# Projecting a tile of nodes two steps ahead, inside a pass over neighbour rows

## The edit

In tile step i the projection's parts move as follows. Turning and multiplying are done for tile i + 2 instead of i + 1, on steps 6 and 8 of TensorE's stream (they were on 2 and 4). VectorE takes the products of tile i + 1, made in the tile step before, on steps 1 and 3 (they were on 5 and 7), and the rest of its chain moves up: square on 5, reduce on 7, the scale on 11 and 13. `fill` for tile i + 2 stands on step 5. ScalarE copies on step 7 and takes the root on step 9 (they were on 3 and 13). Before the pass, two tiles are turned and multiplied instead of one. The last three tiles' steps are unrolled, and so is one more body of the outer loop. No arithmetic, no buffer and no size changes.

```diff
--- before.py
+++ after.py
@@ -760,9 +760,11 @@
             n = eng.value_load(c.loops[0:1, 0:1], min_val=FLOOR - 1, max_val=MAX_ITERS)
             for q in range(Q):
                 body(0, q, q // 4, True)
-            with eng.Fori(0, T // 2 - 1) as j:
+            with eng.Fori(0, T // 2 - 2) as j:
                 for q in range(Q):
                     body(j + 1, q, j * 2 + 2 + q // 4, False)
+            for q in range(Q):
+                body(T // 2 - 1, q, T - 3 + q // 4, False)
             for q in range(Q):
                 body(T // 2, q, T - 1 if q < 4 else None, False)
             with eng.Fori(T // 2, n) as j:
@@ -770,12 +772,13 @@
                     body(j + 1, q, None, False, False)
 
         def beside_loops(eng, body):
-            with eng.Fori(0, T // 2) as j:
+            with eng.Fori(0, T // 2 - 1) as j:
                 for side in range(2):
                     for u in range(2 * H0):
                         body(j * 2 + side, u, side)
-            for u in range(2 * H0):
-                body(T - 1, u, 0)
+            for i in range(T - 3, T):
+                for u in range(2 * H0):
+                    body(i, u, i % 2)
 
         @block.sync
         def _(sp):
@@ -913,7 +916,9 @@
         v.reciprocal(self.mv[:, :, 1], self.sd[:]).then_inc(self.set_up, 1)
         ve.wait_ge(self.set_up, 2)
         self.fill(ve, 0)
-        for u in range(5, 16, 2):
+        ve.wait_ge(self.turned, 1)
+        self.fill(ve, 1)
+        for u in range(1, 16, 2):
             self.dve(ve, 0, 0, u, used)
 
     def fill(self, ve, k):
@@ -929,29 +934,27 @@
             ve.wait_ge(self.chain, base + n)
 
         if u == 1:
-            ve.wait_ge(self.turned, k)
-            self.fill(ve, k)
-        elif u == 5:
             ve.wait_ge(self.product, k + 1)
             v.tensor_tensor(tile(g.own, k), self.ps_a[:, 0:D], g.bias1[:], ALU.add).then_inc(self.own, 1)
+        elif u == 3:
             if not (isinstance(k, int) and k == 0):
                 ve.wait_ge(used, k * H0)
             v.tensor_tensor(self.v1[:, side, :].rearrange("p (h e) -> p h e", h=H0)[:, :, 0:HD],
                             self.ps_a[:, D:2 * D].rearrange("p (h e) -> p h e", h=H0),
                             g.bias_qkv[:, 2 * D:3 * D].rearrange("p (h e) -> p h e", h=H0), ALU.add).then_inc(self.valued, 1)
-        elif u == 7:
             v.tensor_tensor(tile(g.qk, k), self.ps_b[:], g.bias_qkv[:, 0:2 * D], ALU.add).then_inc(self.added, 1)
-        elif u == 9:
+        elif u == 5:
             ve.wait_ge(self.added, k + 1)
             lk(1, v.tensor_tensor(self.sq[:], tile(g.qk, k), tile(g.qk, k), ALU.mult))
-        elif u == 11:
+        elif u == 7:
             lk(2, v.tensor_reduce(self.ss[:], self.sq[:].rearrange("p (h d) -> p h d", d=HD), AX, ALU.add))
             v.tensor_tensor(self.ss[:], self.ss[:], self.pre[:], ALU.mult).then_inc(self.summed, 1)
-        elif u == 15:
+        elif u == 11:
             ve.wait_ge(self.rooted, k + 1)
             lk(3, v.tensor_scalar(self.ss[:], self.ss[:], NORM_EPS, None, ALU.max))
             lk(4, v.reciprocal(self.ss[:], self.ss[:]))
             lk(5, v.tensor_tensor(self.ss[:], self.ss[:], g.post[:], ALU.mult))
+        elif u == 13:
             qk = tile(g.qk, k).rearrange("p (h d) -> p h d", d=HD)
             v.tensor_tensor(qk, qk, bcast(self.ss[:], HD), ALU.mult).then_inc(self.scaled, 1)
 
@@ -1001,6 +1004,7 @@
         zeroed, weights, cleared = s("kf_zeroed"), s("kf_weights"), s("kf_cleared")
         place = lambda h, b: (ps_m[(h * NB + b) // UNITS], (h * NB + b) % UNITS * (HD + 1))
         last_one = lambda i: isinstance(i, int) and i == T - 1
+        last_two = lambda i: isinstance(i, int) and i >= T - 2
 
         def dve_pre(ve):
             nc.vector.memset(zero[:], 0.0).then_inc(zeroed, 1)
@@ -1015,14 +1019,16 @@
             pe.wait_ge(made0, H0)
             for m in ps_m:
                 nc.tensor.matmul(m[:], zero[:, 0:P], zero[:, P:P + 512], start=True, stop=False, skip_group_check=True)
-            pj.pe_turn(pe, 0)
-            pj.pe_times(pe, 0)
+            for k in range(2):
+                pj.pe_turn(pe, k)
+                pj.pe_times(pe, k)
 
         def act_pre(ac):
             act_start(ac)
             ac.wait_ge(pj.measured, 2 * T + 1)
             nc.scalar.activation(pj.sd[:], pj.sd[:], ACT.Sqrt).then_inc(pj.ln_rooted, 1)
-            pj.act_copy(ac, 0)
+            for k in range(2):
+                pj.act_copy(ac, k)
             pj.act_root(ac, 0)
 
         def pe_beside(pe, i, u, side):
@@ -1030,10 +1036,10 @@
                 pe.wait_ge(pj.masked, 1)
             if u == 0 and not last_one(i):
                 pe.wait_ge(pj.valued, i + 1)
-            if u == 2 and not last_one(i):
-                pj.pe_turn(pe, i + 1)
-            if u == 4 and not last_one(i):
-                pj.pe_times(pe, i + 1)
+            if u == 6 and not last_two(i):
+                pj.pe_turn(pe, i + 2)
+            if u == 8 and not last_two(i):
+                pj.pe_times(pe, i + 2)
             if u % 2:
                 h = u // 2
                 ready(pe, i, h)
@@ -1049,9 +1055,9 @@
                 wrap(ac, i)
             if u % 2 == 0:
                 lin(ac, i, u // 2)
-            if u == 3 and not last_one(i):
-                pj.act_copy(ac, i + 1)
-            if u == 13 and not last_one(i):
+            if u == 7 and not last_two(i):
+                pj.act_copy(ac, i + 2)
+            if u == 9 and not last_one(i):
                 pj.act_root(ac, i + 1)
 
         def dve_beside(ve, i, u, side):
@@ -1061,6 +1067,9 @@
                 quad(ve, i, u // 2)
             elif not last_one(i):
                 pj.dve(ve, i + 1, 1 - side, u, used)
+                if u == 5 and not last_two(i):
+                    ve.wait_ge(pj.turned, i + 2)
+                    pj.fill(ve, i + 2)
 
         made0 = s.known["kf_features"]
         sage(nc, s, c, "sage1", g.table_x, g.agg, g, dict(dve=dve_pre, pe=pe_pre, act=act_pre),
```

## The computation

```python
xn = _layernorm(x)                                   # 3125 x 256
# first neighbour sum (stage "sage1"), 53125 edges
nbr_sum  = jax.ops.segment_sum(xn[src], dst, num_segments=n)
own_part = xn @ w1_r.T + b1
# projection of the same rows, 8 heads of 32
q, k, v = split(xn @ Wqkv.T + bqkv)
qn = _normalize(q * scale) * (scale * temperature)
kn = _normalize(k) * scale
v1 = concatenate([ones, v], axis=-1); vN = v1 / N
# the key side: one small matrix per head, summed over all nodes
kv_mod = einsum('bhni,bhnj,bhne->bhije', kn, kn, vN)
kv     = einsum('bhnd,bhne->bhde', kn, vN)
vsum   = sum(vN, axis=-2)
...
```

## The kernel as it stood

| | us |
|---|---|
| time, median of 3 (lowest to highest) | 4629.51 (4627.89 to 4645.68) |
| the profiled execution, its time | 4625.79 |
| the profiled execution, its span | 4623.1 |
| key-feature instructions of the stage, first to last start | 292.2 to 861.4 |
| granted TensorE clock, mean of the span, as a share of full speed | 0.661 |

### Its profile

The page is one execution under the profiler, slowest core; times in us unless marked ns, Lnnn a source line. Parts: engine busy times, 40 slices in busy tenths (PEclk is TensorE's granted clock), DMA queues, the critical chain, the costliest instruction groups (busy, mean ns, idle before and its releaser), DMA issues. The chain is left out here.

```text
span 4623.1 us, 61255 instructions
## 1 busy us (share of the span) xinstructions
PE 2729.1 (59%) x12706; PEld 2298.9 (50%) x12706; DVE 2198.9 (48%) x8788; ACT 1064.0 (23%) x3826; POOL 2424.0 (52%) x2443
## 2 busy tenths in 40 slices
PE   0158888447999982634994545553425555533584
PEld 0037777327999981524994433443313334322473
DVE  4456666434344443330224357777546676772122
ACT  0001111002222220100110134443414444430231
POOL 2557777746666664013110277777447777732323
PEclk9556666565555555856997567555567776765797
DMA  7433333323323333003454022222214333320444
GB/s 187 99 77 91 92 91 91 99 55 87 82 79 83 78 88 65 0 16 113 151 186 140 18 55 54 46 55 53 42 51 97 99 99 98 98 41 31 135 137 136
DMA packets 256626, 392.53 MB, mean 85 GB/s; under 512 B 94092, under 2 KB 172962, under 8 KB 256512
## 3 DMA queue, kind: packets, MB, share of 16 engines
q0 software_dynamic: 104928, 271.85, 22.8%
q1 hardware_dynamic: 88714, 73.40, 5.4%
q10 hardware_dynamic: 62870, 46.17, 4.0%
HBM read 331.09 MB, written 60.12 MB: 85 GB/s over the span
## 5 line engine op out<-in xcount | busy, mean ns | idle before, releaser
L2141 PE MATMUL g_ps<-g_scaled,ident 128*128 128x132 f32 (+1 forms) x1920 | 601.5, 483 | 689.1 <-ACT g_scaled L2127 689.0
L2141 PEld LDWEIGHTS g_ps<-g_scaled,ident 128*128 128x128 f32 x1920 | 447.5, 287 | 858.6 <-ACT g_scaled L2127 595.0
L794 POOL DMA_INDIRECT sage_rows<-table_y,sage_idx x480 | 493.2, 1027 | 253.4 <-issue 139.9
L794 POOL DMA_INDIRECT sage_rows<-table_x,sage_idx x480 | 502.0, 1046 | 205.6 <-issue 135.6
L2051 POOL DMA_INDIRECT g_rows<-table_g,g_idx x480 | 511.2, 1065 | 183.8 <-issue 145.3
L2051 POOL DMA_INDIRECT g_rows<-table_l,g_idx x480 | 479.7, 999 | 186.7 <-issue 142.3
L2127 ACT ACTIVATE g_scaled<-g_rows,g_weight 128x66 f32<-128x66 f32 (+1 forms) x1920 | 535.1, 361 | 0.1
L1124 PEld LDWEIGHTS qf_y<-mix,qf_featT 128*128 128x128 f32 (+1 forms) x2000 | 448.2, 333 | 0.0
L1124 PE MATMUL qf_y<-mix,qf_featT 128*128 128x33 f32 (+1 forms) x2000 | 435.2, 390 | 0.0
L1042 PE MATMUL kf_m<-pj_v,kf_feat 128*128 128x33 f32 (+1 forms) x2000 | 362.0, 350 | 75.2 <-DVE kf_feat L870 74.8
L1042 PEld LDWEIGHTS kf_m<-pj_v,kf_feat 128*128 128x128 f32 (+1 forms) x2000 | 352.8, 277 | 99.7 <-DVE kf_feat L870 86.8
(11 more groups left out here) (485 smaller groups left out, 3951.4 us busy)
## 6 DMA issues: line engine op xcount, KB each, us to landing
e_wi<-in_L_ffn_w_dram SPq DMA_DIRECT2D x52, 512.0 KB, 4.5
e_xin<-sorted ACTq DMA_DIRECT2D x116, 129.0 KB, 2.1
e_wo<-in_L_ffn_w_dram SPq DMA_DIRECT2D x26, 512.0 KB, 4.2
e_wi<-in_L_ffn_W_dram SPq DMA_DIRECT2D x17, 512.0 KB
e_wo<-in_L_ffn_W_dram SPq DMA_DIRECT2D x17, 512.0 KB, 3.9
sorted<-clear_zero ACTq DMA_DIRECT2D x1, 8448.0 KB
sage_rows<-table_x,sage_idx POOLq DMA_INDIRECT x480
sage_rows<-table_y,sage_idx POOLq DMA_INDIRECT x480, 2.8
```

What stands on the lines that cost most here:

```text
L794: nc.gpsimd.indirect_dma_start(rows_[:, q % SAGE_RING, u, :], None, table, bass.IndirectOffsetOnAxis(ap=idx[:, q // 4, k:k + 1], axis=0)). ...
L2141: last = nc.tensor.matmul(ps[k % BANKS][:, 0:W], c.ident[:], scaled[:, k % 2, u, :], start=(u == 0), stop=(u == GROUP - 1))
```

## Measured

Change in run time: -0.77%.

| | before | after |
|---|---|---|
| time, median of 5 (lowest to highest), us | 4643.03 (4627.89 to 4645.68) | 4601.74 (4599.89 to 4607.38) |
| the profiled execution, its time, us | 4625.79 | 4607.38 |
| the profiled execution, its span, us | 4623.1 | 4605.1 |

The ratio is 0.9923, with a 95% interval of 0.9902 to 0.9943: the change takes 0.77% off (0.57 to 0.98%). The first three runs before had a median of 4629.51 us; two more, taken beside the changed kernel, moved it to 4643.03 us. The five runs before differ by up to 18 us, so the ratio, which uses all runs and stands for about 36 us, says more than the difference of the two medians (41 us).

A forecast was written before the change was run, and what follows sets the result against it. The prediction took GpSimd to set the stage's pace, with 39.7 us of its waiting for VectorE as the most recoverable: 4629.5 - 27 + 1.5 = 4604 us, with 4590 to 4625 us holding it 8 times in 10.

The forecast's parts named there:

- the wait that was to go: VectorE's stand before taking the product, once per tile step: 7.3 us each, 175.6 us in 24 times, expected to vanish.
- the sum: Forecast time: 4629.5 us, less 27 us of GpSimd's waiting given back, plus 1.5 us for the prologue, making 4604 us.
- GpSimd sets the pace of the stage, not TensorE or VectorE: Between 300 and 860 us GpSimd was said to work or stand in its own gaps for all but 39.7 us.
- TensorE, 89% busy, cannot be far behind: In the same stage, TensorE's only slack was said to be its 68.0 us of waits for features.
- 39.7 us is the most that can be given back, since the gathers are untouched: GpSimd's 28 waits for VectorE's additions between 300 and 860 us were taken as the most that reordering other engines could return.
- the 27 us: The part of GpSimd's 39.7 us of waiting for VectorE that the prediction expected back.
- The product has been ready since the tile step before: After the change VectorE would find each product made one tile step earlier, so its 7.3 us stand per tile should go.
- VectorE will stand for feature slots instead: VectorE's stand would move to waits for feature slots, in shorter pieces that a ring of four groups can absorb; no size given.
- The second tile in the prologue costs 1 to 2 us: Before the pass, preparing two tiles instead of one was to add 1 to 2 us, counted as 1.5 us.
- The rival: Mid-step multiplication delays TensorE's heads 4 to 7; GpSimd's waits stay 40 us, time 4633 us; no chance of its own given.

## Looking back

### Why the prediction was right, and where it was not

**The outcome.** The prediction said 4604 us, 25.5 us or 0.55% under before. Measured were 4601.74 us and 0.77% (0.57 to 0.98%). The direction was right and the wait that was to go went; whose pace the stage follows was told wrongly, and the sum was too small. That 4604 us lies so near to 4601.74 us is in part luck: it was counted from 4629.51 us, the median of the first three runs before, and from the 4643.03 us of all five the same 25.5 us would have led to 4617.5 us.

**The main cause.** In the kernel before, VectorE came to take a product that was made in the same tile step and stood 7.3 us for it in each of 24 steps (175.6 us). The weave, from the first to the last key-feature matmul, took 568.0 us, which made a tile step 568.0 / 25 = 22.7 us long. GpSimd needs less for its 16 gathers with their gaps (70 gathers were busy for 74.29 us between 500 and 600 us, so 16 x (1.06 + 0.30) = 21.8 us), so the ring of gathered rows filled and GpSimd stood too. With the change VectorE does not stand there (the wait is gone from the trace), the weave takes 814.2 - 291.0 = 523.2 us, or 20.9 us per tile, GpSimd no longer waits in it, and its gathers take 645.4 us from the first to the last start instead of 689.3 us. That GpSimd's waiting hung on VectorE's stand is shown by a kernel in which the product was only taken later in the same tile step: GpSimd's idle time fell by as much (30 us, 205.6 to 175.6 us) and the time to 4607.10 us. The rest of the gain, 13.5 us, lies inside the gather instructions (below).

**"GpSimd sets the pace of the stage, not TensorE or VectorE": wrong for the kernel before.** The pace came from the chain of filling, turning, copying and multiplying inside one tile step, for which VectorE stood. Between 300 and 860 us GpSimd worked or stood in its own gaps for 93% of the time and still was the follower. With a ring of eight groups in place of four the weave took 568.1 us, as long as before, VectorE stood as long (175.5 us), and GpSimd gained 19.4 us once. Only after the change does GpSimd set the pace: VectorE then waits 169.0 us for rows to land (2.6 us before).

**"TensorE, 89% busy, cannot be far behind": not borne out.** With the change it ran 420 instead of 389 matmuls between 500 and 600 us and was busy for less of that time, 84.79 instead of 88.73 us, at a mean granted clock of 0.66 instead of 0.60 (its two levels are 1.2 and 2.4 GHz, 0.50 and 1). It still waited 77.2 us for features, where it had waited 68.0 us. Its busy share was no measure of its room.

**"39.7 us is the most that can be given back, since the gathers are untouched": this is the step that mis-sized the sum.** The sum took GpSimd's 39.7 us of waiting for VectorE as its limit, put 27 us down for it, and nothing for the gathers themselves. Of the 39.7 us, 28 x 0.30 = 8.4 us were the gap between any two gathers, so some 31 us were to be had, and GpSimd's idle time fell by just that (205.6 to 174.4 us): the 27 us was a little low. But the gathers were not untouched: their own time fell from 502.0 to 488.5 us, 13.5 us that the sum had put at nothing without a reason. So the gather pass gave back 43.9 us, more than the stated limit. A gather takes 0.945 us undisturbed; one that starts while VectorE multiplies or adds two tiles of SBUF lasts until 0.82 us after that instruction's end. With the new order nearly as many gathers are held so (191 instead of 203), but for 0.17 instead of 0.24 us. With the look-ahead alone, all steps at their old places, the waits were gone as well (175.6 us idle) but the gathers took 504.0 us, with 201 holds of 0.25 us, and the pass 661.3 us. With VectorE's feature multiplication cut in two they took 482.2 us, and the pass 639.4 us. Why this order, and not the old one, lets the gathers start later inside VectorE's instructions is not settled; no run isolated it.

**"The product has been ready since the tile step before": true, but not what was needed.** Taking the product four steps later, without any look-ahead, brought 0.84% (0.59 to 1.09%); the look-ahead without the new places 0.23% (0.09 to 0.38%): its gathers were not shorter, and it lost some 14 us to longer gathers in a later pass, in both of its traces.

**"VectorE will stand for feature slots instead": wrong.** In the changed kernel it stands for gathered rows, 169.0 us between 300 and 860 us; its waits for TensorE come to 0.6 us in all.

**"The second tile in the prologue costs 1 to 2 us": not seen.** From the first gather to the first key-feature matmul it was 293.4 - 264.6 = 28.8 us before and 291.0 - 262.5 = 28.5 us after.

**The rival, multiplication in the middle of the step making VectorE stand as long as before:** did not happen; no wait of that size is left on VectorE but the one for gathered rows.

**The spans of the two traces differ by 18 us only, where the ratio of the runs stands for about 36 us.** The gather pass is 43.9 us shorter in them, but 10 us are lost on paper because the first trace before caught a quick first attention pass (634.4 us; 644.7 us in a second trace of the same kernel), and 8.5 us because the projection between the two neighbour passes ran at 1.2 GHz throughout in the trace after (110.4 against 101.9 us), which also comes and goes within one kernel. Another 6 us went to the join behind the second pass (154.5 us at a mean granted clock of 0.86 before, 160.9 us at 0.82 after); a second trace of the kernel before had 150.4 us at 0.90 there.

### What to carry to other kernels

An engine that works or stands in its own gaps for 93% of the time can still be a follower. A longer buffer in front of it tells: here it bought one buffer's worth once (19.4 us) and left the stage as slow as before, so the other side set the pace. Had only short delays been in the way, I would have expected the waits to vanish; no run here shows that case. Before building look-ahead, try to take the result later in the same step; here that was enough. Once GpSimd's gathers set the pace, count their mean duration as well as their waits, since VectorE's instructions with two SBUF operands stretched them here, by 48.4 us in 480 before the change.

### What the hardware showed that I had not expected

- The hold: an indirect gather of 128 rows takes 0.945 us undisturbed, and up to about 1.5 us when it starts inside a VectorE multiplication of 0.72 us. At most two gathers in a trace, all within 25 us of the weave's start, took longer (1.85 us in the changed kernel, 3.79 us with the product taken late); those ended 0.82 us after the last of several VectorE instructions in a row. Over 480 gathers the hold was 48.4 us before, 34.9 us after, 28.6 us with the multiplication cut in two.
- The hold can differ over a whole pass whose code is the same: in the kernel with the look-ahead alone the gathers of the second attention pass took 1094 ns on average against 1065 ns before, in both of its traces.
- The same 154 projection matmuls took 53 us at a mean granted clock of 0.65 and 65 us at 0.50, in two executions of one kernel.
